# A two-layer graph attention kernel: input normalisation by groups, weights two ahead, input loads behind the rows, a sum moved to TensorE

### What is the reference?

```python
def gat(x, src, dst, W, a_src, a_dst, b):        # src, dst with a self loop for each node
    h = x @ W.T
    e = leaky(( h @ a_src)[src] + (h @ a_dst)[dst], 0.2)
    ex = exp(e - segment_max(e, dst)[dst])
    alpha = ex / segment_sum(ex, dst)[dst]
    return segment_sum(h[src] * alpha[:, None], dst) + b

def reference(x, ...):
    r = maximum(layernorm(x), 0.0)
    h = leaky(graph_norm(gat(r, W1, ...)), 0.01)
    h = graph_norm(gat(h, W2, ...))
    return x + leaky(h + r, 0.01)
# graph_norm: over all nodes, w * (x - ms * mean) * rsqrt(var + eps) + bias
```

### What was edited?

- The input is normalised group by group: each group of five windows is centred, squared, reduced, given its reciprocal and handed on before the next. ScalarE does the squares and roots of group k + 1 between the windows of group k. The squares lie in another buffer, of one group.
- On SyncE the weights are loaded after the first input group, the other four groups behind them.
- In `finish` VectorE computes the own weights of window w + 2 (before, w + 1) after window w; ScalarE weighs window w + 1 before it squares window w.
- In the second `finish` the five input loads come after all row loads.
- `acc` is cleared when the first graph norm is ready (before, when all sums were turned).
- In the last loop TensorE adds residual and offset in PSUM, by two products with the identity; before, GpSimd added them in SBUF.

```diff
+            load_x(0, big)
...
+            for k in range(1, len(x_loads)):
+                load_x(k, big[:, x_loads[k][0] * BXW:])
@@ SyncE, load_inputs
-                    if l == 1 and w % RING == RING - 1 and k < len(x_loads):
-                        first, n = x_loads[k]
-                        sp.dma_start(x_homes[k][...], x[...]).then_inc(x_loaded[k], 16)
+                if l == 1:
+                    for k in range(len(x_loads)):
+                        load_x(k, x_homes[k])
@@ GpSimd
-            pool.wait_ge(s["sums_turned"], NW)
+            pool.wait_ge(s["gn_ready"], 1)
             pool.memset(acc[:, :], 0.0).then_inc(s["acc_clear"], 1)
...
-            pool.wait_ge(s["gn_ready"], 2)
-            for w in range(NW):
-                pool.wait_ge(s["hres_made"], w + 1)
-                pool.tensor_tensor(turned_w[..., w % 4, :, :], turned_w[..., w % 4, :, :], wide(gn_off), ALU.add).then_inc(s["hro_made"], 1)
@@ ScalarE, finish
+                weigh(0)
                 for w in range(NW):
                     self_weights(w + 2)
-                    weigh(w)
-                    square(w - 1)
-                square(NW - 1)
+                    if w + 1 < NW:
+                        weigh(w + 1)
+                    square(w)
@@ ScalarE, table
+                for w in range(NW):
+                    first_turn(l, w // RING, w % RING)
+                    k = w // X_LOAD + 1
+                    if l == 0 and k < len(x_loads):
+                        if w % X_LOAD == 2:
+                            square_x(k)
+                        if w % X_LOAD == 3:
+                            deviation(k)
@@ TensorE, after finish(1)
+            pe.wait_ge(s["gn_ready"], 2)
+            for w in range(NW):
+                pe.wait_ge(s["hres_made"], w + 1)
+                if w >= RING:
+                    pe.wait_ge(s["v_made"], w + 1 - RING)
+                res = bank_back[w % RING][0:BLOCK, 0:BXW].rearrange("p (b c) -> p b c", b=BPW)
+                pe.matmul(res, ident[0:BLOCK, 0:BLOCK], turned_w[0:BLOCK, w % 4, :, :], start=True, stop=False)
+                pe.matmul(res, ident[0:BLOCK, 0:BLOCK], wide(gn_off), start=False, stop=True).then_inc(s["hro_made"], 1)
@@ VectorE, finish
                 weights(0)
+                weights(1)
                 for w in range(NW):
                     unite(w)
-                    weights(w + 1)
+                    weights(w + 2)
@@ VectorE, input, for each group k
                 dve.tensor_tensor(xw, xw, ..., ALU.subtract).then_inc(s["centred"], 1)
+                dve.wait_ge(s["square_made"], k + 1)
+                link(dve.tensor_reduce(xs[0:BLOCK, 0, blocks], squares[...], AX, ALU.add))
+                dve.tensor_scalar(xs[0:BLOCK, 1, blocks], xs[0:BLOCK, 0, blocks], 1.0 / C, EPS, ALU.mult, ALU.add).then_inc(s["var_ready"], 1)
+                dve.wait_ge(s["std_ready"], k + 1)
+                link(dve.reciprocal(xs[0:BLOCK, 0, blocks], xs[0:BLOCK, 2, blocks]))
+                for at in range(w, w + n):
+                    normal_x(at)
@@ VectorE, last loop
                 dve.wait_ge(s["hro_made"], w + 1)
-                dve.tensor_tensor(u_of(w), u_of(w), turned_w[0:BLOCK, w % 4, :, :], ALU.add).then_inc(s["v_made"], 1)
+                dve.tensor_tensor(u_of(w), u_of(w), bank_back[w % RING][...], ALU.add).then_inc(s["v_made"], 1)
```

More of the change, by code:

```diff
@@ L224, in gat_kernel @@
         xn = xn.rearrange("p (b k c) -> p b k c", b=RING, k=BPW)
-        squares = room[:, RING * WIN:RING * WIN + 2 * X_LOAD * BXW]
+        squares = t_flt.rearrange("p r k e -> p (r k e)")[:, 0:X_LOAD * BXW]
         side = sb("side", [P, RING * WIN])
@@ L292, in gat_kernel @@
         names = """weights_in consts_made own_vector own_scalar own_pool pool_passed sp_passed pe_passed act_passed
-        pad_written firsts_in first_row first_spread check_in check_done centred square_used edges_done flag_psum flag_ready
+        pad_written firsts_in first_row first_spread check_in check_done centred edges_done flag_psum flag_ready
         wt_psum wt_copied square_made var_ready std_ready acc_clear
@@ L472, in passed, with load_x @@
                 sp.sem_inc(s["sp_passed"], 1)
-            for k, (w, n) in enumerate(x_loads):
-                sp.dma_start(big[0:BLOCK, w * BXW:(w + n) * BXW].rearrange("p (w c) -> p w c", c=BXW),
+            def load_x(k, to):
+                w, n = x_loads[k]
+                sp.dma_start(to[0:BLOCK, 0:n * BXW].rearrange("p (w c) -> p w c", c=BXW),
                              x[w * WIN:(w + n) * WIN, :].rearrange("(w p b) c -> p w (b c)", p=BLOCK, b=BPW)).then_inc(x_loaded[k], 16)
+            load_x(0, big)
             def column(ap):
@@ L669, in load_inputs @@
                     sp.dma_start(h_in[0:BLOCK, w % RING, :, :], of_window(table, w)).then_inc(ring["h_landed"][w % RING], 16)
-                    k = w // RING
-                    if l == 1 and w % RING == RING - 1 and k < len(x_loads):
-                        first, n = x_loads[k]
-                        sp.dma_start(x_homes[k][0:BLOCK, 0:n * BXW].rearrange("p (w c) -> p w c", c=BXW),
-                                     x[first * WIN:(first + n) * WIN, :].rearrange("(w p b) c -> p w (b c)", p=BLOCK, b=BPW)).then_inc(x_loaded[k], 16)
+                if l == 1:
+                    for k in range(len(x_loads)):
+                        load_x(k, x_homes[k])
             store_windows(0)
@@ L791, in _ @@
             finish(1)
-            pool.wait_ge(s["gn_ready"], 2)
-            for w in range(NW):
-                pool.wait_ge(s["hres_made"], w + 1)
-                pool.tensor_tensor(turned_w[0:BLOCK, w % 4, :, :], turned_w[0:BLOCK, w % 4, :, :], wide(gn_off), ALU.add).then_inc(s["hro_made"], 1)
         @block.scalar
@@ L998, in finish, with square_x, deviation @@
                 self_weights(1)
+                weigh(0)
                 for w in range(NW):
                     self_weights(w + 2)
-                    weigh(w)
-                    square(w - 1)
-                square(NW - 1)
+                    if w + 1 < NW:
+                        weigh(w + 1)
+                    square(w)
                 act.wait_ge(s["gn_var"], l + 1)
                 act.activation(shift, tmp_s, ACT.Sqrt).then_inc(s["gn_std"], 1)
-            for k, (w, n) in enumerate(x_loads):
+            def square_x(k):
+                w, n = x_loads[k]
                 act.wait_ge(s["centred"], k + 1)
[L1009 to L1013, removed]
+                act.activation(squares[0:BLOCK, 0:n * BXW], big[0:BLOCK, w * BXW:(w + n) * BXW], ACT.Square).then_inc(s["square_made"], 1)
+            def deviation(k):
+                w, n = x_loads[k]
+                blocks = slice(w * BPW, (w + n) * BPW)
+                act.wait_ge(s["var_ready"], k + 1)
+                act.activation(xs[0:BLOCK, 2, blocks], xs[0:BLOCK, 1, blocks], ACT.Sqrt).then_inc(s["std_ready"], 1)
+            square_x(0)
             act.wait_ge(s["wt_psum"], 2)
@@ L1018, in _ @@
                 act.activation(wext[0:C, l, C + 1:ROW], psT[0:C, 2 * C + 2 * l:2 * C + 2 * l + 2], ACT.Copy).then_inc(s["wt_copied"], 1)
+            deviation(0)
             def first_turn(l, i, r):
@@ L1028, in make_table @@
             def make_table(l):
-                over(act, NW, lambda i, r: first_turn(l, i, r))
+                for w in range(NW):
[6 more added lines that the diff above has]
+                            deviation(k)
                 for w in range(max(NW - COPY_LAG, 0), NW):
@@ L1046, in _ @@
                 if w >= 4:
-                    act.wait_ge(s["v_made"], w - 3)
+                    act.wait_ge(s["hro_made"], w - 3)
                 for b in range(BPW):
@@ L1834, in finish, with normal_x @@
                 dve.wait_ge(s["gn_ready"], l + 1)
[L1836 to L1842, removed]
+            def normal_x(w):
+                r = w % RING
+                since(dve, "xt_done", w + 1 - RING)
+                dve.scalar_tensor_tensor(out=xn[0:BLOCK, r, :, :], in0=big[0:BLOCK, w * BXW:(w + 1) * BXW].rearrange("p (b c) -> p b c", c=C), scalar=0.0,
+                                         in1=xs[0:BLOCK, 0, w * BPW:(w + 1) * BPW].unsqueeze(2).to_broadcast([BLOCK, BPW, C]), op0=ALU.max, op1=ALU.mult).then_inc(s["xn_ready"], 1)
             for k, (w, n) in enumerate(x_loads):
@@ L1850, in _ @@
                 dve.tensor_tensor(xw, xw, xs[0:BLOCK, 3, blocks].unsqueeze(2).to_broadcast([BLOCK, n * BPW, C]), ALU.subtract).then_inc(s["centred"], 1)
[L1851 to L1865, removed]
+                dve.wait_ge(s["square_made"], k + 1)
+                link(dve.tensor_reduce(xs[0:BLOCK, 0, blocks], squares[0:BLOCK, 0:n * BXW].rearrange("p (b c) -> p b c", c=C), AX, ALU.add))
+                dve.tensor_scalar(xs[0:BLOCK, 1, blocks], xs[0:BLOCK, 0, blocks], 1.0 / C, EPS, ALU.mult, ALU.add).then_inc(s["var_ready"], 1)
[3 more added lines that the diff above has]
+                    normal_x(at)
```

(2 more changed lines are left out.)

### What does the profiler show before the change?

The page is one execution under the profiler, slowest core; times in us unless marked ns, Lnnn a source line. Parts: engine busy times, 40 slices in busy tenths (PEclk is TensorE's granted clock), DMA queues, the critical chain, the costliest instruction groups (busy, mean ns, idle before and its releaser), DMA issues.

```text
span 6627.5 us, 114691 instructions
## 1 busy us (share of the span) xinstructions
PE 4266.8 (64%) x26155; PEld 3296.9 (50%) x26155; DVE 4209.6 (64%) x11341; ACT 3531.1 (53%) x9388; POOL 4768.3 (72%) x5022
## 2 busy tenths in 40 slices
PE   4677677677677766766665556666666656656661
PEld 4555555555555555554544445445445445445451
DVE  5777777777777777764566345655655655655636
ACT  2455555555555555545665256556556556656644
POOL 2777777777777777777775477777777777777764
PEclk7555555555655556555575555755755765755755
DMA  3222222222222222233221222232232232222322
GB/s 100 61 60 58 58 59 60 58 58 61 58 58 60 58 58 59 60 58 63 53 62 44 54 63 54 62 64 54 61 65 53 62 65 53 63 64 52 64 41 82
DMA packets 347002, 397.23 MB, mean 60 GB/s; under 512 B 194214, under 2 KB 256339, under 8 KB 345464
## 3 DMA queue, kind: packets, MB, share of 16 engines
q0 software_dynamic: 156000, 247.42, 19.7%
q1 hardware_dynamic: 190496, 144.47, 7.8%
HBM read 330.66 MB, written 62.43 MB: 59 GB/s over the span
## 4 chain that ended last, share of the span: by engine, by line
POOL 69%; issue 23%; PE 3%; DVE 2%; DMA 1%; SPq 1%; ACT 1%; POOLq 0%; DVEq 0%; ACTq 0%
POOL big L738 69%; PE bank L1076 1%; DMA arena<-table 1%; PE bank L1325 1%; ACT arena L985 0%; DVE big L1801 0%; PE bank L1141 0%; DMA big<-in_x_dram 0%; DVE big L1942 0%; SPq L476 0%; SPq L669 0%; DVE big L1947 0%; DVE room L1936 0%; PE bank L1199 0%; PE bank L1315 0%
## 5 line engine op out<-in xcount | busy, mean ns | idle before, releaser
L738 POOL DMA_INDIRECT big<-table,c_idx x4875 | 4612.8, 946 | 1681.7 <-issue 1484.9
L848 ACT ACTIVATE side<-bank 64x512 bf16<-64x512 f32 (+1 forms) x1365 | 738.4, 541 | 1706.5 <-PE bank L1106 1593.1
L1141 PE MATMUL bank<-room,big 128*98 128x64 f32 x9750 | 1576.1, 336 | 1.1
L1141 PEld LDWEIGHTS bank<-room,big 128*98 128x98 f32 x9750 | 1477.6, 249 | 16.7
L836 ACT ACTIVATE big<-big,c_w 128x97 f32<-128x97 f32 x4875 | 1392.7, 364 | 0.1
L1106 PE MATMUL bank<-ident,room 128*64 128x128 f32 x4875 | 1194.4, 388 | 140.4 <-ACT side L848 76.1
L1504 DVE TENSOR_TENSOR arena<-bank,arena 125x500 f32 x979 | 663.4, 678 | 370.0 <-DVE arena L1504 83.8
L1106 PEld LDWEIGHTS bank<-ident,room 128*64 128x64 f32 x4875 | 688.9, 157 | 332.6 <-issue 185.5
L1167 PE MATMUL bank<-arena 128*125 128x250 bf16 x1958 | 555.1, 401 | 439.7 <-DVE arena L1504 304.5
L1226 PE MATMUL bank<-ident,c_v 128*25 128x128 f32 x195 | 79.7, 409 | 1028.5 <-DVE c_v L1629 1028.5
L1627 DVE TENSOR_REDUCE c_own<-bank 128x50 f32<-128x150 f32 x195 | 61.0, 313 | 921.7 <-DMA big<-table,c_idx 893.0
(11 more groups left out here) (258 smaller groups left out, 5428.5 us busy)
## 6 DMA issues: line engine op xcount, KB each, us to landing
big<-table,c_idx POOLq DMA_INDIRECT x4875
counts_d<-arena SPq DMA_DIRECT2D x89, 488.3 KB
big<-table SPq DMA_DIRECT2D x150, 193.4 KB
arena<-counts_d SPq DMA_DIRECT2D x6, 3125.0 KB
a_win<-table SPq DMA_DIRECT2D x975, 0.5 KB
table<-room SPq DMA_DIRECT2D x50, 193.4 KB
arena<-table SPq DMA_DIRECT2D x50, 193.4 KB
t_int<-dst_pad SPq DMA_DIRECT2D x576, 12.5 KB
```

The costliest lines, as they stand in the source:

```text
L738: pool.indirect_dma_start(rows[:, r, t, :], None, table, bass.IndirectOffsetOnAxis(ap=c_idx[:, r, t:t + 1], axis=0)).then_inc(ring["gather ...
L848: act.activation(onehot_t[0:W, k % TURN_BUFS, 0:n * P], psX[0:W, 0:n * P], ACT.Copy).then_inc(s["onehot_copied"], 1)
L1141: last = pe.matmul(bank_sum[PAIR[r]][0:SUMS, k * W:(k + 1) * W], rows[:, r, t, 0:SUMS], onehot[:, r, t, :], start=(t % GT == 0), stop=(t % ...
```

### What were the times without the change?

| What | Value |
|---|---|
| time, median of 3 runs | 6628.48 us (6628.19 to 6628.9) |
| the profiled execution's own time | 6629.3 us |
| its span | 6627.5 us |
| granted TensorE clock, mean over the span | 0.593 of full |
| busy: PE, DVE, ACT, POOL | 4266.8, 4209.6, 3531.1, 4768.3 us |
| share of the chain that ended last, on POOL's gathers (L738) | 69% |
| `x` groups 1 to 5 reach VectorE (L1848) | 11.4, 19.5, 27.6, 35.7, 43.8 us |
| clearing of `acc` on POOL at the start | 6.6 to 17.2 us |
| first table windows on TensorE (L1325) | 54.9 us |
| last projection of the first table (L1076) | 116.1 to 119.7 us |
| first sums of the rows in `finish`, layers 1 and 2 (L985) | 3540.5, 6455.8 us |
| statistics on TensorE (L1315), layers 1 and 2 | 3612.8, 6545.5 us |
| the last loop begins | 6553.5 us |

### What happened to the run time?

Change in run time: -0.62%.

| | before | after |
|---|---|---|
| median of the runs beside each other | 6628.33 us (4 runs) | 6586.17 us (4 runs, 6584.69 to 6588.86) |
| span of the profiled execution | 6627.5 us | 6584.7 us |
| ratio | | 0.9938, 95% interval 0.992 to 0.9955 |

What follows compares the result with a forecast made beforehand. The end was taken as bound by the table on TensorE, the rows of `finish` and the last loop. Gains of 33 (tail), 4 (start) and 5 (first `finish`) less 2 (clearing) make 40 us: 6588 us, range 6568 to 6607.

Steps and rivals of the forecast that it cites:

- The second `finish`: Second `finish`: its chain of waits goes through row and input loads; moving the inputs behind the rows gives back 17 us.
- the first `finish`: First `finish`: with own weights two windows ahead it gains 5 us.
- Weights two ahead: Both `finish` stages: VectorE needs 2.0 us a window, GpSimd 2.1; taken as 2.5 instead of 2.7, 5 us each.
- The last loop: Last loop: the addition moved from GpSimd to TensorE makes a window 2.2 us instead of 2.67, 12 us less.
- The queue: End of the kernel: inputs, then outputs, 4.8 MB each at 120 GB/s, need 80 us from the last row load.
- the tail's gain: Second `finish` to the end: 33 us gained, with the end near 6594 us set by the transfers.
- The start: First table: TensorE begins near 26 us instead of 54.9, stops after seven windows until a store lands near 68; 4 us gained.
- The clearing of `acc`: After the first `finish`: the clearing, 10.6 us, stops stretching a small VectorE operation but delays the first window's scaling; 2 us lost.

### Why was the prediction right, and which terms were not?

The prediction was 6588 us and the time is 6586.17 us. The main causes are two, both in the tail of the kernel. Loading the inputs behind the rows in the second `finish` gave 17.4 us: made alone in the kernel before, it took the time to 6611.3 us from 6629.3 (18.1 us by the medians, 17.4 us in the stretch from that stage's first sums to the end), and the stage fell from 89.8 to 72.3 us. Moving the addition of the offset from GpSimd to TensorE gave 13.9 us: with GpSimd's addition put back alone the changed kernel took 6601.3 us instead of 6586.2, and the last loop accounts for 13.9 us of that. The other 11.5 us of the 42.8 are the own weights two windows ahead, 3.5 us in each `finish`, and the later clearing of `acc`, 4.5 us.

- **The second `finish`.** The prediction read from the chain that rows waited behind input loads in one queue, and compared the stage with the first `finish`, which has no such loads. 17 us were forecast, 17.4 measured. By the durations of the five input loads, 8.1 us each where they follow one another at the start, the gain would have been put at 40 us; the comparison of a stage with its twin in the same trace came within 0.4 us.
- **Weights two ahead.** 5 us were forecast for each `finish`, from a window of 2.5 us. A window took 2.58 us and each stage gave 3.5 us. The step that was off is the 2.0 us at which VectorE's need of a window was put: it was busy for 61.3 of 68 us in the first `finish`, near 2.45 us a window (an estimate from the sum), against 47.9 of 71 us before. What was missed is a wait that the overlap made: the smallest operation of the weights, 0.16 us before, now falls beside GpSimd's addition and takes 0.90 us (19.9 us in the stage instead of 4.7), and it lies on the chain in window after window. No run takes it away alone, so its price in the stage is argued. The line is in the timeline after:

```profile
3577.91 1.00 POOL L781 TENSOR_TENSOR arena<-arena 125x384 f32<-125x384 f32 x1
3578.03 0.90 DVE L1817 TENSOR_TENSOR z_col<-z_col 125x4 f32<-125x4 f32 x1
3578.84 0.54 DVE L1842 TENSOR_TENSOR big<-big,arena 125x384 f32<-125x384 f32 x1
```

- **The last loop.** TensorE was forecast to set it at 2.2 us a window, a value that no row gave, below the 2.6 us worked out for a clock of about half (four instructions of 384 columns by its row of 475 ns for 256 are 2.85 us). That step failed: TensorE ran at half clock for its first six microseconds only, at 2 x 1.28 us a window, and then at the full one, where a product takes 0.65 us from start to start, and VectorE sets 1.87 us a window. 12 us were forecast for the loop, 13.9 measured, and the nearness is partly luck: 0.8 us less in each of 25 windows would be 20 us. Counted from the loop's start, VectorE was done 16.2 us sooner and not 20, partly because it waited 5.2 us for TensorE's first products, and the outputs' queue kept 2.3 us of the 16.2.
- **The queue.** The prediction took the tail's gain, 33 us, from the queue: 4.8 MB of inputs and then 4.8 MB of outputs at 120 GB/s. Measured, from the first sums of the second `finish` on, were 34.9 us, with the queue at 121 to 127 GB/s, and 82.9 us from the first input's issue (6501.8 us) to the end, against the 80 forecast. The last row load went out at 6501.5 us, which is 6509.4 without the 7.9 us gained ahead of this stage, against the 6512 forecast. Two small slips are in the sum: 6512 and 80 are 6592, not 6594, and four row loads of 0.198 MB with one input of 0.96 MB are 1.75 MB, not 1.73. That the queue sets the end held too: with the offset left out VectorE was done 4.1 us sooner and the end moved by 0.4 us.
- **The start.** 4 us were forecast and 0 measured: with the old start put back the changed kernel took 6585.9 us. The mechanism was named rightly: TensorE fills the ring of four table buffers early and then waits for the first store. It did so after seven windows, as forecast, and waited 28.6 us. The term that was off is the landing of that store, taken as 68 us and measured at 72.6 us, and the 4.6 us between them use up the 4 us of gain. The store stood behind the load of the order check, 1.6 MB; with that load moved behind the stores it landed at 60.6 us and the table ended 10.5 us sooner, though the check then came so late that the kernel took 13 us more. That old and new start end together is a coincidence of two limits: before, TensorE began at 54.9 us and reached the eighth window at 74.98 us without a wait; after, the store lets it go on at 73.70 us.
- **The clearing of `acc`.** 2 us lost were forecast, 4.5 us were gained: with one window of weights ahead and the early clearing put back together the kernel took 6599.0 us, and the stretch from the statistics to the second table was 12.97 us again instead of 8.43. The step that failed is that the clearing would hold the scaling of the first window. It holds only some VectorE operations: a `TENSOR_SCALAR` waits for its end (4.76 us instead of 0.21), two-input additions beside it take their usual 0.56 us. The Trainium skill has this in the page "SBUF — State Buffer", section "Who interferes with whom": an instruction of VectorE with two inputs in SBUF contends with a GpSimd instruction that reads SBUF, not with one that only writes it, while one in a two-port mode contends with either. The traces agree with the part on two inputs, on both sides: beside the clearing, which only writes, such additions were not held, and beside GpSimd's addition, which reads, one took 1.34 us instead of 0.54. That the held `TENSOR_SCALAR` was in a two-port mode fits, but no trace shows an instruction's mode.

The errors were of both signs: 4 us too much for the start and 1.5 for the first `finish`, against 6.5 too little for the clearing and 1.9 for the tail. So the sum, 40 us forecast and 42.8 found between the traces, came nearer than its terms, and that part of it is luck.

### What carries over to other kernels?

In one queue a transfer also costs what it makes the transfers behind it wait, here 17.4 us for rows behind inputs and 12 us for a store behind a check's load: put the loads that are needed last behind those needed first, and ask of a ring's first store what lies ahead of it. But follow the moved load to its own reader: the check's load, moved behind the stores, gave the table 10.5 us and cost the kernel 13. Before an addition is shared out to another engine, look at how long its neighbour's instructions get: 25 additions on GpSimd stretched VectorE's busy time in the last loop from 55 us to 74. When work is taken off an engine at the end of a kernel, compare its new end with that of the outputs in the queue; here 4.1 us more taken off VectorE moved the end by 0.4 us.

### What did the runs show of the hardware?

- Which of VectorE's instructions GpSimd's work holds depends on both kinds. Beside a `MEMSET` of GpSimd (10.57 us) a `TENSOR_SCALAR` from SBUF to SBUF took 4.76 us, to the memset's very end, while one that reads PSUM (0.26 us), additions of two SBUF inputs (0.26 and 0.56 us) and VectorE's own `MEMSET` (1.73 us) took their usual time. The clearing at the start of each kernel, 6.62 to 17.20 us, shows it once more on an instruction that takes 0.18 us alone:

```profile
13.65 3.57 DVE L1872 TENSOR_SCALAR xs<-xs 125x20 f32<-125x20 f32 x1
```

- Beside GpSimd's `TENSOR_TENSOR` additions of two SBUF inputs took 1.34 instead of 0.54 us, down to one of 4 columns (0.90 instead of 0.16 us).
- One SyncE queue moved windows of 125 partitions at 121 to 127 GB/s, whether loads or stores, with a third of the DMA engines' time busy (share 0.33). The Trainium skill, page "DMA: Bandwidth & Descriptors", section "Why a DMA increments its semaphore by 16 and not by 1", says that a transfer is spread over the largest number of engines up to 16 that divides the size of its slowest dimension. By that rule, an estimate, 125 partitions get 5 of 16 engines, 0.31 of their time. The trace nearly agrees with its 0.33, and each store of the table raised its semaphore in six steps, one at its issue and five as it landed (for the first, 58.0 us and then 71.7 to 72.6 us). No run here tried another partition count.
- TensorE, at half clock through the second `finish` and then idle for 6 us, ran its first products in the last loop at half clock (1.2 GHz, 1.28 us from one to the next) and the later ones, from about 6532 us on, at the full one (2.4 GHz, 0.65 us); it had worked without a gap from 6526.3 us until then. It still had the full clock while it worked with gaps, busy for 7.9 and 8.3 us of two stretches of 10 us, and was back at half at 6573 us, with its last product ended at 6569.6.
